# A reordered opening in halves over two DMA queues, and another placing of the score-maximum pairs, in a fused attention and mixture-of-experts kernel

## The edit

The rows of constants (`k_t`, `q_t`) are made first, by ScalarE and VectorE instead of GpSimd; the ones in `v_one` are written last by GpSimd. Centring of the weights goes from GpSimd to VectorE. x is normalised in two halves, and TensorE transposes the first as soon as it is there. The work of GpSimd for unit 1 in the opening (squares, scaling, splitting) goes to VectorE. For units 0 and 1 ScalarE writes `turned_hi` and `turned` both straight from PSUM; unit 0 is scaled, turned, split and stored in halves, three quarters of the stores on SyncE's queue and the high part of the second half on ScalarE's. The transposes of unit 0 stand among unit 1's products, those of unit 1 behind unit 2's. In the loop the 20 pairs are placed 2,2,1,1,3,1,2,1,2,3,2,0 instead of 2,2,1,1,2,2,2,2,2,2,1,1, and the first half's maxima are transposed in step 4 instead of 5. A rounded copy of the identity that nothing read is gone. The FFN is not touched.

```diff
--- before.py
+++ after.py
@@ -87,7 +87,7 @@
 NMAX0 = sum(c[2] < KPB for c in MAX_PAIRS)
 
 
-MAX_PAIRS_OF = [2, 2, 1, 1, 2, 2, 2, 2, 2, 2, 1, 1]
+MAX_PAIRS_OF = [2, 2, 1, 1, 3, 1, 2, 1, 2, 3, 2, 0]
 assert sum(MAX_PAIRS_OF) == NMAX and len(MAX_PAIRS_OF) == NSTEP
 
 
@@ -102,7 +102,7 @@
 PV_EVERY = 2
 QKV_AT = {6: 0, 8: 1, 10: 2}
 TURN_AT = 4
-MAXR_AT = 5
+MAXR_AT = 4
 
 
 USES = dict(scores=(0.12, "act", 0.48, 0), max=(0.18, "dve", 0.60, 0), qkv=(1.4, "act", 0.5, 0),
@@ -143,7 +143,6 @@
         def sem(name):
             return sems.enter_context(nc.semaphore(name))
 
-        ident_r = sb("ident_r", [P, P], F32R)
         select = sb("select", [P, 2, P], BF16)
         causal = sb("causal", [P, P], BF16)
         eps = sb("eps", [P, 1])
@@ -182,7 +181,8 @@
 
         w_loaded, consts_loaded, x_loaded = sem("w_loaded"), sem("consts_loaded"), sem("x_loaded")
         consts_made, pool_step, w_split, w_step = sem("consts_made"), sem("pool_step"), sem("w_split"), sem("w_step")
-        x_half_loaded = sem("x_half_loaded")
+        x_half_loaded, x_half_normed = sem("x_half_loaded"), sem("x_half_normed")
+        scaled_half, k_rows_made, ones_made = sem("scaled_half"), sem("k_rows_made"), sem("ones_made")
         out_loaded, out_w_hi, out_w_lo = sem("out_loaded"), sem("out_w_hi"), sem("out_w_lo")
         block_loaded, block_biased = sem("block_loaded"), sem("block_biased")
         out_hi_done, out_lo_done = sem("out_hi_done"), sem("out_lo_done")
@@ -292,6 +292,18 @@
             eng.wait_ge(hi_done, QB * n + half + 1)
             eng.tensor_tensor(turned_lo[:, cols], turned[:, cols], turned_hi[:, cols].bitcast(F32),
                                     ALU.subtract).then_inc(split_done, 1)
+
+        def spill_part(eng, half, part):
+
+            cols = slice(half * BANK, (half + 1) * BANK)
+            for i in range(2):
+                to = spill[half, i].rearrange("s d h c -> (d h) s c")
+                src = (turned_lo if part else turned_hi)[i * HW:(i + 1) * HW, cols].bitcast(F32)
+                if part:
+                    eng.dma_start(to[:, 2 if i else 1, :], src).then_inc(spilled[half], 16)
+                else:
+                    eng.dma_start(to[:, 0:2, :] if i else to[:, 0:3:2, :],
+                                  src.unsqueeze(1).broadcast_to([HW, 2, BANK])).then_inc(spilled[half], 16)
 
         @block.sync
         def _(sp):
@@ -432,11 +444,14 @@
                             sp.sem_inc(rows_seen, 1)
                         fetch_rows(n + 2, (g + 2) % GROUPS, 0)
 
-            sp.wait_ge(rows_made, 1)
-            for half in range(QB):
-                spill_rows(0, half)
-            for half in range(QB):
-                fetch_rows(0, 0, half)
+            for part in range(2):
+                sp.wait_ge(split_done if part else hi_done, 1)
+                spill_part(sp, 0, part)
+            sp.wait_ge(rows_made, 2)
+            fetch_rows(0, 0, 0)
+            sp.wait_ge(split_done, QB)
+            spill_part(sp, 1, 1)
+            fetch_rows(0, 0, 1)
             for half in range(QB):
                 spill_rows(1, half)
             fetch_rows(1, 1, 0)
@@ -473,7 +488,9 @@
             def x_round(b, r, where):
 
                 c, half = r % EC, r // EC
-                if r == 0:
+                if r == 0 and b == 0:
+                    pe.wait_ge(x_half_normed, 1)
+                elif r == (0 if b else EC):
                     pe.wait_ge(x_normed, b + 1)
                 to = take(where, "x", r, (x_lo_done, X_ROUNDS * b + r + 1))
                 for i in range(KPB):
@@ -493,7 +510,10 @@
 
             def qk_turn(n, half, where):
 
-                pe.wait_ge(scaled, n + 1)
+                if n == half == 0:
+                    pe.wait_ge(scaled_half, 1)
+                else:
+                    pe.wait_ge(scaled, n + 1)
                 to = take(where, "turn", half, (affine, QB * n + half + 1))
                 for i in range(KPB):
                     last = turn(to[:, i * P:(i + 1) * P], qk[:, half * KPB + i, :, :].rearrange("p a c -> p (a c)"))
@@ -567,6 +587,8 @@
 
                 qb, kt = STEPS[e]
                 w = step_width(e)
+                if n == e == 0:
+                    pe.wait_ge(ones_made, 1)
                 if step_is_diagonal(e):
                     pe.wait_ge(masked, NDIAG * n + DIAG0[e] + 1)
                 else:
@@ -682,12 +704,12 @@
                     if n == 0:
                         pe.wait_ge(x_lo_done, EC * (2 * r // KPB + 1))
                     qkv_round(n, n, r, ("prologue", n))
-            for half in range(QB):
-                qk_turn(0, half, ("prologue", 0))
+                    if n and r >= QKV_ROUNDS - QB:
+                        qk_turn(0, r - QKV_ROUNDS + QB, ("prologue", 0))
+            for r in range(QKV_ROUNDS - 1):
+                qkv_round(2, 2, r, ("prologue", 2))
             for half in range(QB):
                 qk_turn(1, half, ("prologue", 1))
-            for r in range(QKV_ROUNDS - 1):
-                qkv_round(2, 2, r, ("prologue", 2))
             for m in range(NMAX):
 
                 max_pair(0, 0, m, ("prologue", 0))
@@ -765,6 +787,17 @@
                     act.wait_ge(split_done, QB * n + half - 1)
                 nc.scalar.activation(turned[:, half * BANK:(half + 1) * BANK], bank(where, "turn", half)[:], ACT.Identity,
                                      scale=affine_cols[:, 0:1], bias=affine_cols[:, 1:2]).then_inc(affine, 1)
+
+            def first_turned(n, half):
+
+                act.wait_ge(qk_turned, QB * n + half + 1)
+                if n:
+                    act.wait_ge(split_done, QB * n + half - 1)
+                    act.wait_ge(spilled[half], SPILL_INC)
+                cols = slice(half * BANK, (half + 1) * BANK)
+                for to, done in ((turned_hi, hi_done), (turned, affine)):
+                    nc.scalar.activation(to[:, cols], bank(("prologue", n), "turn", half)[:], ACT.Identity,
+                                         scale=affine_cols[:, 0:1], bias=affine_cols[:, 1:2]).then_inc(done, 1)
 
             def store_u(n, qb):
                 act.wait_ge(pv_done, PV_FREE + NSTEP * n + LAST_STEP[qb] + 1)
@@ -845,8 +878,9 @@
                         nc.scalar.activation(w_out_hi[:], w_out_raw, ACT.Copy).then_inc(out_w_hi, 1)
                         nc.scalar.activation(w_xa_hi[:], w_xa_raw, ACT.Copy).then_inc(out_w_hi, 1)
 
+            act.wait_ge(k_rows_made, 1)
+            nc.scalar.activation(front["k_t"][:], k_rows[:].broadcast_to([P, 2 * SLABS * L]), ACT.Copy).then_inc(rows_made, 1)
             act.wait_ge(consts_made, 1)
-            nc.scalar.activation(ident_r[:], ident[:], ACT.Copy)
             x_rstd0(0)
             act.wait_ge(w_centred, 1)
             nc.scalar.activation(w_hi_v, raw_w, ACT.Copy).then_inc(w_rounded, 1)
@@ -855,16 +889,19 @@
             for n in range(2):
                 for r in range(QKV_ROUNDS):
                     store_qkv(n, n, r, ("prologue", n))
+                    if n and r < QB:
+                        act.wait_ge(consts_loaded, 16)
+                        first_turned(0, r)
+                        if r == QB - 1:
+                            act.wait_ge(hi_done, QB)
+                            spill_part(nc.scalar, 1, 0)
                 if n == 0:
                     qk_rstd0(0)
-            act.wait_ge(consts_loaded, 16)
-            for half in range(QB):
-                store_turned(0, half, ("prologue", 0))
             qk_rstd0(1)
-            for half in range(QB):
-                store_turned(1, half, ("prologue", 1))
+            first_turned(1, 0)
             for r in range(QKV_ROUNDS - 1):
                 store_qkv(2, 2, r, ("prologue", 2))
+            first_turned(1, 1)
             store_max(0, 0, ("prologue", 0))
             batches(slots)
             store_u(UNITS - 1, 1)
@@ -881,12 +918,14 @@
                 pool.wait_ge(pool_step, made[0])
 
 
+            step(nc.gpsimd.memset(k_rows[:], 0.0))
+            for row in (ROWS_QK, ROWS_QK + 1, ROWS + ROWS_QK, ROWS + ROWS_QK + 1):
+                step(nc.gpsimd.affine_select(out=k_rows[:], in_=k_rows[:], compare_op=ALU.not_equal, fill=-1.0, base=-row,
+                                             pattern=[[0, 1]], channel_multiplier=1))
+            nc.gpsimd.memset(eps[:], EPS).then_inc(k_rows_made, 1)
             nc.gpsimd.memset(ident[:], 0.0)
             nc.gpsimd.memset(select[:], 0.0)
-            nc.gpsimd.memset(causal[:], 0.0)
-            nc.gpsimd.memset(eps[:], EPS)
-            nc.gpsimd.memset(k_rows[:], 0.0)
-            step(nc.gpsimd.memset(v_one[:, :, :, :, D:2 * D].rearrange("p g t h d -> p (g t h) d"), 1.0))
+            step(nc.gpsimd.memset(causal[:], 0.0))
             step(nc.gpsimd.affine_select(out=ident[:], in_=ident[:], compare_op=ALU.not_equal, fill=1.0, base=0,
                                          pattern=[[-1, P]], channel_multiplier=1))
             for parity in range(2):
@@ -901,16 +940,7 @@
```

(78 more changed lines are left out.)

## The program it belongs to

```python
def layernorm(t): return (t - mean(t)) * rsqrt(var(t) + 1e-5)
# x is (4, 1024, 256); 16 heads of width 16
xn = layernorm(x)
q, k, v = (xn @ W.T for W in (Wq, Wk, Wv))           # split in 16 heads
q, k = layernorm(q) * gq + bq, layernorm(k) * gk + bk  # over the 16 of a head
attn = softmax(where(causal, q @ k.T, -1e30))          # 1024 x 1024 a head
x = x + (attn @ v) @ Wo.T + bo
z = layernorm(x)
p = softmax(z @ gate_w.T + gate_b); top_v, top_i = top_k(p, 2)
for e in range(8):
    gate = count(top_i == e) * sum(top_v)
    inter = z @ wi.T + bi + (z @ lora_A[e].T) @ lora_B[e].T
    out += gate * (relu(inter) @ wo.T + bo2)
x = x + out
```

## The kernel as it stood

| | |
|---|---|
| median of three runs | 983.48 us (983.08 to 989.13) |
| profiled execution | 979.75 us, span 977.9 us |
| busy: TensorE, VectorE, ScalarE, GpSimd | 868.1, 672.8, 562.8, 380.6 us |
| granted TensorE clock, first 6 of 40 slices, in tenths | 9 8 6 6 9 9 |
| TensorE busy, first 6 of 40 slices, in tenths | 1 6 8 9 8 8 |
| GpSimd busy, first 6 of 40 slices, in tenths | 6 1 1 4 2 3 |
| first exponentials of the loop | from 73.99 us |

### Its profile

The page is one execution under the profiler, slowest core; times in us unless marked ns, Lnnn a source line. Parts: engine busy times, 40 slices in busy tenths (PEclk is TensorE's granted clock), DMA queues, the critical chain, the costliest instruction groups (busy, mean ns, idle before and its releaser), DMA issues. The chain is left out here.

```text
span 977.9 us, 19109 instructions
## 1 busy us (share of the span) xinstructions
PE 868.1 (89%) x6880; PEld 607.9 (62%) x6880; DVE 672.8 (69%) x1366; ACT 562.8 (58%) x1209; POOL 380.6 (39%) x428
## 2 busy tenths in 40 slices
PE   1689889988888998898998998899999999999996
PEld 1655555545545555555555543468888888888885
DVE  7577877677987677978767788556646566465542
ACT  2305667677577667677667757765544454444453
POOL 6114234345235235335335531344443443434332
PEclk9866999999999999999999999999999999999999
DMA  2281524645634655543554464120101011010000
GB/s 75 71 189 45 143 72 126 143 118 137 156 92 102 156 127 145 134 115 97 141 148 132 116 153 161 44 67 25 44 1 45 1 44 44 1 44 1 22 22 22
DMA packets 49772, 86.07 MB, mean 88 GB/s; under 512 B 10640, under 2 KB 12048, under 8 KB 49552
## 3 DMA queue, kind: packets, MB, share of 16 engines
q1 hardware_dynamic: 49680, 84.85, 32.7%
HBM read 46.29 MB, written 38.01 MB: 86 GB/s over the span
## 5 line engine op out<-in xcount | busy, mean ns | idle before, releaser
L1149 DVE TENSOR_REDUCE maxima<-ring 128x1 f32<-128x512 f32 (+3 forms) x640 | 369.8, 630 | 123.7 <-PE ring L529 87.6
L788 ACT ACTIVATE prob<-ring 128x512 f32<-128x512 f32 (+2 forms) x640 | 306.4, 563 | 107.8 <-PE ring L559 107.0
L945 POOL TENSOR_SCALAR_AFFINE_SELECT prob<-prob 128x512 f32<-128x512 f32 x128 | 82.2, 643 | 282.7 <-ACT prob L788 282.6
L519 PE MATMUL ring<-f_k_t,f_q_t 48*128 48x512 f32 (+3 forms) x768 | 145.4, 398 | 45.4 <-ACT prob L788 26.0
L1638 POOL TENSOR_TENSOR h<-h 128x512 f32<-128x512 f32 x64 | 90.1, 1408 | 187.3 <-ACT h L1563 187.3
L559 PE MATMUL ring<-f_q_t,f_k_t 64*128 64x512 f32 (+3 forms) x768 | 151.4, 418 | 8.7 <-ACT prob L788 5.9
L577 PE MATMUL u_ps<-prob,f_v_one 128*32 128x512 f32 (+3 forms) x1536 | 149.4, 508 | 1.2 <-ACT u_sb L773 1.2
L1766 DVE TENSOR_TENSOR h_lo<-h,h_hi 128x512 fp32r<-128x512 f32 x64 | 57.2, 894 | 133.1 <-ACT h_hi L1570 133.1
L519 PEld LDWEIGHTS ring<-f_k_t,f_q_t 48*128 48x128 f32 x768 | 76.6, 194 | 91.5 <-ACT f_v_one L751 23.6
L559 PEld LDWEIGHTS ring<-f_q_t,f_k_t 64*128 64x128 f32 x768 | 69.9, 188 | 82.1 <-issue 35.5
L1559 ACT ACTIVATE h<-h_ps,f_bias_in 128x512 f32<-128x512 f32 x64 | 44.0, 687 | 84.0 <-PE h_ps L1468 84.0
(11 more groups left out here) (200 smaller groups left out, 1611.9 us busy)
## 6 DMA issues: line engine op xcount, KB each, us to landing
spill_dram<-turned_hi SPq DMA_DIRECT2D x64, 256.0 KB, 3.5
f_q_t<-spill_dram SPq DMA_DIRECT2D x64, 192.0 KB, 3.8
f_k_t<-spill_dram SPq DMA_DIRECT2D x64, 192.0 KB, 4.6
spill_dram<-turned_lo SPq DMA_DIRECT2D x64, 128.0 KB, 3.2
u_dram<-u_sb SPq DMA_DIRECT2D x32, 256.0 KB, 2.0
v_in<-u_dram SPq DMA_DIRECT2D x16, 256.0 KB
r_in<-r_dram SPq DMA_DIRECT2D x16, 256.0 KB
y_dram<-f_v_one SPq DMA_DIRECT2D x16, 256.0 KB, 2.1
```

What stands on the lines that cost most here:

```text
L519: last = nc.tensor.matmul(to[parity][:, i * w:(i + 1) * w], q_t[rows, g % 2, slab, qt * P:(qt + 1) * P], k_t[rows, g % 2, slab, k0:k0 + w] ...
L788: nc.scalar.activation(prob[:, e % P_RING, parity, s0:s1, 0:w], bank(where, "scores", 2 * pair + parity)[:, 0:(s1 - s0) * w].rearrange("p ...
L945: nc.gpsimd.affine_select(out=tile, in_=tile, compare_op=ALU.is_ge, fill=0.0, base=0, pattern=[[0, HG], [1, P]], channel_multiplier=-1).th ...
L1149: nc.vector.tensor_reduce(maxima[qb][:, slot - KPB * qb, h0:h0 + 2 * many - 1:2], bank(where, "max", 2 * m + parity)[:, 0:many * w].rearra ...
```

## Forecast, written ahead of the run

The opening was taken as one dependency chain whose cuts come off the end, with TensorE the limit in the loop. 983.5 - 11 (opening) - 2 (pairs) gave about 970 us, 8 times in 10 between 962 and 978.

## Measured

The kernel now needs 1.0% less time.

The kernel after took 972.16 us (median, 969.35 to 973.28), the kernel before beside it 983.28 us: a ratio of 0.9895, 95% interval 0.9859 to 0.9931, about 11 us less. The profiled executions stand nearer together, 972.06 against 979.75 us, since the one of before was the fastest of its four. The forecast had the gain over 1%; it measured 1.05%, with an interval that reaches from 0.7 to 1.4%.

What follows compares the result with a forecast made beforehand.

Steps and rivals of the forecast that it cites:

- the gain over 1%: Whole kernel: faster by over 1%, chance 0.69; within 1% 0.28, slower 0.03.
- First term: Opening, normalising x: earlier fills and transposes waiting for four tiles bring the first products about 7 us earlier.
- Second term: Opening, unit 0's rows through DRAM: halves on two queues bring the fetch 4 us sooner, less 0.7 for one subtraction.
- Third term: Attention loop, new placing of the pairs: fewer TensorE waits and a sooner merge take 2 us off, give or take 4.
- The way to no gain: First loop passes: a longer low clock, or stalls from three pairs in a step, pay back the opening's gain; about 982 us.
- three pairs in a step: Attention loop: bunched pairs might stall TensorE's ring for 0.7 us in each of fifteen passes.

## Afterwards

### Why the prediction was right, and where it was wrong

**The time.** The prediction said 970 us, between 962 and 978; the kernel took 972.16 us against 983.28, a ratio of 0.9895 (0.9859 to 0.9931). It rested on three terms: 7 us from the start of the opening, 4 us less 0.7 from the store and fetch of unit 0's rows, and 2 us from the placing of the pairs. The first was right, the second came in part and from another place than it named, and the third was zero in the total. The sum took the opening at 11 us, where its own terms give 10.3. That the total lies so near is partly luck: what the second and third terms lacked was made up by time that no term named.

**The main cause is that GpSimd no longer fills memory while VectorE normalises x.** Before, GpSimd zeroed q_t (3.51 us) and cast k_t (3.65 us) during the normalisation, and two tiles of x took 3.34 and 3.68 us, each until the fill beside it was over, where others took about 0.36; eight tiles took 8.87 us, and TensorE could not begin until 20.84 us. With the fills alone moved ahead of x, to VectorE and ScalarE (and an unread copy of the identity left out, and the ones of v_one written later), the eight tiles took 2.67 us, the exponentials began at 67.96 instead of 73.99 us, and the kernel took 973.41 against 981.48 us (0.9917, 0.9891 to 0.9944). That is 8.1 us of the 10.4 that the whole new opening gives alone (971.1 us; 0.9893, 0.9858 to 0.9928). The remaining 2.3 us is close to the noise in the whole time; in the traces the exponentials came 3.4 us sooner still, at 64.52.

**First term, 7 us sooner at the first product: right.** It measured 6.62 us, from 24.28 to 17.66 us, with the transposes at 13.51 us where 13.5 was forecast. Four tiles were put at 1.5 us, and TensorE began 1.53 us after the first of them. The prediction gave the halves of x a share of this that they have not: with the transposes waiting for all eight tiles, the first product moved by only 0.57 us, since VectorE makes the low part of the weights until 16.3 us and the low parts of x behind it.

**Second term, "the first fetch should follow its stores about 4 us sooner": this step failed.** The fetch follows the first store by 6.92 us, where it was 6.17. The prediction read the wait before the fetch as issue time of eight stores. Most of that time ran beside the landing: the last store of the first half was issued by 43.2 us and the fetch came at 46.59, 3.4 us later; in the new kernel, where the first half is issued alone, SyncE's queue waits 3.7 us for the landing instead. With all of unit 0's stores on one queue the fetch followed the first store by 5.17 us, so halves on one queue are worth 1.0 us there, in that one run, and not 4, and the second queue takes that back. The exponentials came 34.73 us after the first store with one queue and 34.79 with two: at that point the second queue is worth nothing. What this part of the change does give lies ahead of the store: from the first product to the first store the time fell from 16.14 to 13.73 us, 2.4 us less. Unit 0 is scaled in halves, its transposes stand among unit 1's products, and ScalarE writes the rounded copy straight from PSUM; what each of these gives was not tried. From the store to the exponentials the time rose from 33.57 to 34.79 us. The net of these two is 1.2 us and not 3.3. In three other executions with the new opening (one of them with a single queue), where TensorE's first products were not slow, the first product stood at the same place and the exponentials came at 64.2 to 65.0 us, so there the net is 2.4 to 3.1 us: near the forecast in size, but by luck, since it again came ahead of the store.

**Third term, 2 us from the placing: zero in the total, won in the passes and lost again at a lower clock.** Alone, the new placing took 981.37 against 981.48 us (1.0000, 0.9977 to 1.0024). At full clock it does what was forecast: with the same new opening, passes 6 to 12 of the loop's sixteen (counted from 0) took 244.74 us together with the new placing and 246.91 with the old, both at a granted clock of 1.00, 2.2 us less. The gain was lost again where the clock was lower. From the end of pass 12 to the end of the span the new placing took 428.4 to 433.7 us in five traces, the old 426.6 or 426.7 in three; and with the old opening and the new placing, passes 5 and 9 took 40.0 us at a clock of 0.96 instead of 38.4. The prediction priced the term by TensorE's waits, and looked for low clock only in the first passes. That the lower clock goes with the placing is seen in these traces; the mechanism behind it was not tried and stays open.

**The way to no gain, a low clock running longer into the first passes: it did not come there.** The granted clock was 0.50 (1.2 GHz) for 14.5 us after the first exponentials before, and 0.51 for 6.8 us in the new kernel, with one more dip of 4 us at 0.57. The windows of both kernels show it:

```profile
73.99:88.50 14.51, 12.82 (x79) 8.36 (x83) 10.50 (x22) 6.96 (x17) 5.73 (x8) 0.50 0.23 76
```

```profile
66.18:73.00 6.82, 5.46 (x33) 4.44 (x33) 4.12 (x9) 2.44 (x5) 1.06 (x3) 0.51 0.01 2
73.00:76.00 3.00, 2.57 (x27) 1.53 (x26) 2.30 (x5) 2.62 (x8) 2.48 (x2) 1.00 0.35 91
76.00:80.00 4.00, 3.80 (x26) 1.60 (x26) 3.93 (x9) 1.70 (x6) 2.06 (x4) 0.57 0.48 196
```

The first line is the kernel before, the others the kernel after, from the first exponentials on; the third number from the end is the granted clock. Nor did three pairs in a step stall TensorE: its waits for reductions in the loop fell from 13.9 to 9.4 us. From the first exponentials to the end of the second pass the kernel before took 86.82 us and the kernel after 84.30; with the new opening and the old placing it was 84.99. The kernel before had a further dip of the clock in its second pass, so this difference is not all the opening's. Behind it the new kernel took 2.7 us more, with its lower clock in one pair of middle passes and in the late ones. So the traces differ by 7.8 us at the exponentials, by 10.3 at the end of the second pass and by 7.6 at the end. How the rest of the 11.1 us between the medians divides stays open.

### What to carry to other kernels

When a simple operation of VectorE takes many times what its twins take in the same profile, look at what GpSimd runs beside it before counting elements: two fills of constants that nobody waits for cost 8 us, and moving them to engines and a time where nothing is waited for won them back. Before splitting a transfer over queues, read whether the next step waited for the issue or for the landing. And judge an order of work in a loop between points that stand at the same place in both orders, with the granted clock beside each length, and up to the end of the kernel: a gain in every pass at full clock can be lost in stretches at a lower one.

### What the runs showed of the hardware

A small operation pays for the whole of its neighbour. VectorE's product of 128x8 elements took 1.86 us beside GpSimd's centring of 1.93 us, and 0.17 us once the centring had gone to VectorE itself, where it took 1.22 us.

The first products of TensorE are slow for a time that changes from run to run: up to 21.4 us, 18 of them at about 0.41 us each, in one execution of the new opening; only the first, of 0.41 us, in another, and the exponentials then came at 64.52 instead of 66.18 us. The slow ones start 0.21 us apart, the others 0.11. The granted clock in the profile's windows was 1.00 over these products, so that column did not show it; in the kernel before, whose first six took about 0.42 us, it was 1.00 there as well.

With stores from a second issuing queue in flight, those of the first landed later: the fetch that waited for the first half's stores came 6.9 to 7.3 us after the first of them in four executions with two queues in use, and 5.2 us in the one execution with one.

The granted clock can decide what an order of work is worth. Pass 9 took 38.4 us at a clock of 1.00 and 40.0 us at 0.96, with the same instructions in the same order.
